# Gathering edge blocks once, and an earlier logit chain, in the graph passes of a two-layer GNN kernel

**Trace summary.** The page is one execution under the profiler, slowest core; times in us unless marked ns, Lnnn a source line. Parts: engine busy times, 40 slices in busy tenths (PEclk is TensorE's granted clock), DMA queues, the critical chain, the costliest instruction groups (busy, mean ns, idle before and its releaser), DMA issues. The chain is left out here.

```text
span 7845.9 us, 105393 instructions
## 1 busy us (share of the span) xinstructions
PE 5030.0 (64%) x21871; PEld 3584.3 (46%) x21873; DVE 3963.9 (51%) x11254; ACT 1173.2 (15%) x3527; POOL 4408.9 (56%) x4638
## 2 busy tenths in 40 slices
PE   2454554433334896777774778775677774489996
PEld 2444444433333554444443444443444442477875
DVE  9533333211114214777776677777577776811012
ACT  5111111000000221000003000003000002222221
POOL 9277777577774002777771777772677773022221
PEclk9766666555556787777777777777778776599998
DMA  0334343222221003656663565563565664155656
GB/s 9 105 131 133 129 133 120 76 77 80 77 80 38 8 0 126 190 182 191 189 187 104 181 190 185 186 189 96 185 190 184 188 190 141 38 164 172 181 171 198
DMA packets 613008, 1058.18 MB, mean 135 GB/s; under 512 B 195797, under 2 KB 364956, under 8 KB 612764
## 3 DMA queue, kind: packets, MB, share of 16 engines
q1 hardware_dynamic: 422592, 605.82, 23.3%
q0 software_dynamic: 183808, 443.70, 19.9%
q10 hardware_dynamic: 6364, 6.40, 0.2%
HBM read 913.69 MB, written 140.93 MB: 134 GB/s over the span
## 5 line engine op out<-in xcount | busy, mean ns | idle before, releaser
L1493 POOL DMA_INDIRECT x<-gat_rows,gat_pass_index x2496 | 2375.7, 952 | 830.3 <-issue 726.9
L1905 PE MATMUL gat_pass_sum<-gat_pass_msg,gat_pass_onehot 128*128 128x264 f32 x4992 | 2050.5, 534 | 525.3 <-DVE gat_pass_msg L1563 351.6
L535 POOL DMA_INDIRECT gcn_pass_rows<-gcn_rows,gcn_pass_index x1664 | 1574.0, 946 | 651.0 <-issue 457.1
L1905 PEld LDWEIGHTS gat_pass_sum<-gat_pass_msg,gat_pass_onehot 128*128 128x128 f32 x4992 | 1020.6, 241 | 1157.5 <-DVE acc L1552 620.1
L699 PE MATMUL gcn_pass_sum<-gcn_pass_rows,gcn_pass_onehot 128*128 128x128 f32 (+1 forms) x3328 | 767.8, 425 | 1204.4 <-DMA gcn_pass_rows<-gcn_rows,gcn_pass_index 1204.4
L699 PEld LDWEIGHTS gcn_pass_sum<-gcn_pass_rows,gcn_pass_onehot 128*128 128x128 f32 x3328 | 722.2, 329 | 1251.7 <-issue 1138.6
L656 DVE TENSOR_TENSOR acc<-acc,gcn_pass_sum 128x128 f32 (+1 forms) x1664 | 423.5, 255 | 1540.2 <-PE gcn_pass_sum L699 1356.6
L1552 DVE TENSOR_TENSOR acc<-acc,gat_pass_sum 128x264 f32 x2496 | 1049.1, 420 | 185.0 <-issue 123.2
L1563 DVE TENSOR_TENSOR gat_pass_msg<-x,gat_pass_weight 128x512 f32<-128x512 f32 x1248 | 838.9, 672 | 61.9 <-issue 61.7
L2448 DVE TENSOR_SCALAR moe_xe<-moe_x,moe_scale,moe_shift 128x256 f32<-128x256 f32 x112 | 55.7, 539 | 794.9 <-DMA moe_w<-in_L_ffn_W_dram 784.3
L2395 POOL DMA_INDIRECT slot_rows<-moe_y,moe_target x112 | 110.1, 983 | 596.2 <-DVEq L2458 577.4
(11 more groups left out here) (394 smaller groups left out, 5604.0 us busy)
## 6 DMA issues: line engine op xcount, KB each, us to landing
gat_pass_onehot<-hot SPq DMA_DIRECT2D x156, 1024.0 KB
moe_w<-in_L_ffn_W_dram SPq DMA_DIRECT2D x112, 1024.0 KB
gat_pass_hot_t<-hot_t SPq DMA_DIRECT2D x156, 512.0 KB
hot<-gcn_pass_onehot SPq DMA_DIRECT2D x104, 512.0 KB, 3.4
gcn_pass_onehot<-hot SPq DMA_DIRECT2D x104, 512.0 KB
x<-gat_rows,gat_pass_index POOLq DMA_INDIRECT x2496
gcn_pass_rows<-gcn_rows,gcn_pass_index POOLq DMA_INDIRECT x1664
hot_t<-gcn_pass_turned_sb SPq DMA_DIRECT2D x104, 256.0 KB, 2.1
```

The costliest lines, as they stand in the source:

```text
L535: pool.indirect_dma_start(slots[:, h, j, :], None, table, bass.IndirectOffsetOnAxis(ap=index[:, h, j:j + 1], axis=0))\
L1493: pool.indirect_dma_start(rows[:, s // 2, s % 2 * HALF + j, :], None, table, bass.IndirectOffsetOnAxis(ap=index[:, s, j:j + 1], axis=0))\
L1905: pe.matmul(sums[k % 4][:, 0:MW], onehot[:, s, k, :], msg[:, (2 * s + k // HALF) % RING, k % HALF, :], start=True, stop=True).then_inc(sum ...
```

**Timings so far.**

| what | value |
| --- | --- |
| median of three runs | 7836.94 us (7834.14 to 7841.62) |
| the profiled execution's own time | 7848.53 us |
| its span in the profile | 7845.9 us |
| busy: PE, DVE, ACT, POOL | 5030.0, 3963.9, 1173.2, 4408.9 us |
| POOL gathers in GAT passes (L1493) | 2496 |
| POOL gathers in GCN passes (L535) | 1664 |

**Computes.**

```python
# GCN, twice (widths 128 and 64)
norm = dinv[src] * dinv[dst]
agg = segment_sum(h[src] * norm[:, None], dst) + h * (dinv * dinv)[:, None]

# GAT, three times (4 heads of 64), self-loops appended to src and dst
e = leaky_relu(al_s[src] + al_d[dst], 0.2)
ee = exp(e - segment_max(e, dst)[dst])
alpha = ee / (segment_sum(ee, dst)[dst] + 1e-16)
out = segment_sum(alpha[:, :, None] * h[src], dst)
```

**Modification.** Rows are now gathered by block: 784 gathers a pass (98 steps of 8) into a ring of 48 row slots, and an item finds its block's slot in a register. Tables made in the edge preparation say which step must have landed before an item step (`need_of`), how many items must be done before a slot is gathered again (`free_of`), and each item's slot and tile (`item_of`). GpSimd reports a step as landed after it has issued half of the next one.

```diff
+BSTEPS = -(-KT // (2 * HALF)) * 2
+RB = 6 * HALF
+def gather_blocks(pool, net, table, slots, index, gathered, indexed, go, landed, freed):
+    def row(s, j):
+        pool.indirect_dma_start(slots[:, s * HALF + j, :], None, table,
+                                bass.IndirectOffsetOnAxis(ap=index[:, s, j:j + 1], axis=0)).then_inc(gathered[s], 16)
+    def step(q, s, turn, first=False):
+        if not first:
+            pool.wait_ge(freed, pool.value_load(net.free_of[0:1, bass.ds(q, 1)], min_val=1, max_val=NIP))
+            pool.sem_inc(go, 1)
+        pool.wait_ge(indexed, q + 1)
+        pool.sem_inc(go, 1)
+        for j in range(HALF // 2):
+            row(s, j)
+        if not (first and s == 0):
+            pool.wait_ge(gathered[(s - 1) % 6], (turn if s else turn - 1) * P + P)
+            pool.sem_inc(landed, 1)
+        for j in range(HALF // 2, HALF):
+            row(s, j)
...
```

In the GCN passes TensorE loads eight slots per step and waits on `landed`:

```diff
-                    pe.wait_ge(gathered[s], turn * P + P)
+                    pe.load(slot, net.flat_items[:, bass.ds(q * SUP, HALF)])
+                    pe.wait_ge(landed, pe.value_load(net.need_of[0:1, bass.ds(q, 1)], min_val=1, max_val=BSTEPS))
+                    pe.sem_inc(reached, 1)
...
-                        pe.matmul(sums[j % 4][:, 0:width], onehot[:, s, j, :], rows[:, s, j, :],
+                        at = pe.snap(slot[j], min_val=0, max_val=RB - 1) * width
+                        pe.matmul(sums[j % 4][:, 0:width], onehot[:, s, j, :], flat_rows[:, bass.ds(at, width)],
```

In the GAT passes a product takes one item where it took two, ScalarE picks the logit columns item by item and writes the exponentials straight into one of two PSUM banks (VectorE copied them there before), and the logits read the picked columns:

```diff
-                def hold_weights(b, s):
-                    dve.wait_ge(raised, b + 1)
-                    ch.mark(dve.tensor_copy(weight, tails[:, :, 0:HEADS]))
...
+                def multiply(b, m, k):
+                    row = flat_rows[:, bass.ds(dve.snap(slot[k % HALF], min_val=0, max_val=RB - 1) * GW, D)]
+                    out = msg[:, (2 * m + k // HALF) % RING, k % HALF, 0:D]
+                    dve.tensor_tensor(out.rearrange("p (h f) -> p h f", f=HID), row.rearrange("p (h f) -> p h f", f=HID),
+                                      over(weight[m % 2][:, k, :], HID), ALU.mult).then_inc(ready, 1)
+                def load_items(b, u):
+                    dve.load(slot + tile[u * HALF:(u + 1) * HALF],
+                             net.flat_items[:, bass.ds(b * (2 * SUP) + u * SUP, SUP)])
...
                 def pick(b, s, turn):
+                    act.wait_ge(landed, act.value_load(net.need_of[0:1, bass.ds(b * 2 + 1, 1)], min_val=1,
+                                                       max_val=BSTEPS))
+                    act.sem_inc(reached, 1)
                     for u in range(2):
-                        act.wait_ge(gathered[2 * s + u], turn * P + P)
-                    act.activation(cols[:].rearrange("p h k -> p k h"), rows[:, s, :, D:GW], ACT.Copy)\
-                        .then_inc(picked, 1)
+                        act.load(slot, net.flat_items[:, bass.ds((b * 2 + u) * SUP, HALF)])
+                        for j in range(HALF):
+                            at = act.snap(slot[j], min_val=0, max_val=RB - 1) * GW + D
+                            last = act.activation(cols[:, :, u * HALF + j], flat_rows[:, bass.ds(at, HEADS)], ACT.Copy)
+                    last.then_inc(picked, 1)
...
+                    act.activation(weight[n], diff[:, 0:SUP], ACT.Exp).then_inc(raised, 1)
+                    act.activation(tails[:, :, 0:HEADS], diff[:, 0:SUP], ACT.Exp).then_inc(kept, 1)
```

More of the change, by code:

```diff
@@ L59 @@
 AX = mybir.AxisListType.X
+assert BSTEPS % 6 == 2 and BSTEPS * HALF <= KP and NIP - (NT - 1) <= BSTEPS * HALF and NIP <= 18 * RB
 assert NS * SUP == NIP and NS % RING == 1 and NIP % P == P // 2
@@ L357, in _ @@
                     ch.mark(dve.tensor_copy(ends[:, :, n, :], dst_f[:, :, at:at + 1].broadcast_to([P, KC, HEADS])))
-                ch.link(dve.tensor_copy(item_b[:], item_f[:]))
+                ch.link(dve.tensor_copy(item_b[:], item_f))
                 dve.sem_inc(root, 1)
-                for n in range(6):
+                for n in range(4):
                     what, s = n // 2, n % 2
@@ L458, in _ @@
                 pe.wait_ge(root, 4)
-                for n in range(6):
-                    rows_of, s = (src_f, dst_f, last_f)[n // 2], n % 2
+                for n in range(4):
+                    rows_of, s = (dst_f, last_f)[n // 2], n % 2
                     in_item_order(pe, bank[n], s, lambda c: rows_of[:, c, :], item_f).then_inc(pe_done, 1)
@@ L480, in _ @@
                     mm.then_inc(masked, 1)
+                pe.wait_ge(root, 6)
+                for s in range(2):
+                    mm = pe.matmul(bank[4 + s][0:1, 0:IC], net.ones[0:17, 0:1], past[:, s * IC:(s + 1) * IC],
+                                   start=True, stop=True)
+                mm.then_inc(ringed, 1)
 ITEM_HALVES = (slice(0, 4 * P), slice(4 * P, NIP))
@@ L541, in gather_rows @@
         turn(i, False)
+def gather_blocks(pool, net, table, slots, index, gathered, indexed, go, landed, freed):
[15 more added lines that the diff above has]
+            row(s, j)
+    for s in range(6):
+        step(s, s, 0, first=True)
+    with pool.Fori(1, BSTEPS // 6) as i:
+        for s in range(6):
+            step(i * 6 + s, s, i)
+    for s in range(2):
+        step(BSTEPS - 2 + s, s, BSTEPS // 6)
+    pool.wait_ge(gathered[1], (BSTEPS // 6) * P + P)
+    pool.sem_inc(landed, 1)
 def index_step(act, columns, index, gathered, indexed, q, h, turn):
@@ L555, in gcn_pass @@
     with Stage(nc, name) as st:
-        index = st.sb("index", [P, DEPTH, HALF], I32)
-        rows, onehot = st.sb("rows", [P, DEPTH, HALF, width]), st.sb("onehot", [P, DEPTH, HALF, P])
+        index = st.sb("index", [P, 6, HALF], I32)
+        rows, onehot = st.sb("rows", [P, RB, width]), st.sb("onehot", [P, DEPTH, HALF, P])
         sums = st.banks(4, "sum")
-        gathered = [st.sem(f"gathered{h}") for h in range(DEPTH)]
+        gathered = [st.sem(f"gathered{h}") for h in range(6)]
+        landed, reached = st.sem("landed"), st.sem("reached")
         indexed, go, summed, added, begun = (st.sem(x) for x in ("indexed", "go", "summed", "added", "begun"))
@@ L574, in _ @@
             def _(pool):
-                gather_rows(pool, table, rows, net.src_of, index, gathered, indexed, go, summed,
-                            lambda q: (q - DEPTH + 1) * HALF, own_index=False)
+                gather_blocks(pool, net, table, rows, index, gathered, indexed, go, landed, summed)
             @block.sync
@@ L622, in number @@
                 def number(q, h, turn):
-                    index_step(act, net.src_of, index, gathered, indexed, q, h, turn)
-                for h in range(DEPTH):
+                    index_step(act, net.src_col, index, gathered, indexed, q, h, turn)
+                for h in range(6):
                     number(h, h, 0)
-                if make:
+                if not make:
+                    with act.Fori(1, BSTEPS // 6) as i:
+                        for h in range(6):
+                            number(i * 6 + h, h, i)
+                    for h in range(2):
+                        number(BSTEPS - 2 + h, h, BSTEPS // 6)
+                else:
                     for s in range(DEPTH):
                         copy_turned(s, s, 0)
[L630 to L635, removed]
+                    with act.Fori(0, 7) as i:
+                        for k in range(12):
+                            number(i * 12 + 6 + k, k % 6, i * 2 + 1 + k // 6)
+                            copy_turned(i * 12 + 4 + k, k % DEPTH, i * 3 + 1 + k // DEPTH)
+                    for q in range(90, BSTEPS):
+                        number(q, q % 6, q // 6)
+                        copy_turned(q - 2, (q - 2) % DEPTH, (q - 2) // DEPTH)
+                    for q in range(BSTEPS - 2, STEPS):
+                        copy_turned(q, q % DEPTH, q // DEPTH)
             @block.vector
@@ L688, in turn_over @@
                         mm.then_inc(turned, 1)
+                slot = [pe.alloc_register(f"{name}_s{j}") for j in range(HALF)]
+                flat_rows = rows[:].rearrange("p n w -> p (n w)")
                 def sum_up(q, s, turn, fresh=False):
-                    pe.wait_ge(gathered[s], turn * P + P)
+                    pe.load(slot, net.flat_items[:, bass.ds(q * SUP, HALF)])
+                    pe.wait_ge(landed, pe.value_load(net.need_of[0:1, bass.ds(q, 1)], min_val=1, max_val=BSTEPS))
+                    pe.sem_inc(reached, 1)
                     if make:
@@ L1486, in _ @@
             def _(pool):
[L1487 to L1503, removed]
+                gather_blocks(pool, net, table, rows, index, gathered, indexed, go, landed, ready)
             @block.sync
@@ L1543, in _ @@
                 tile = [dve.alloc_register(f"{name}_t{j}") for j in range(SUP)]
-                marks = 13
+                slot = [dve.alloc_register(f"{name}_s{j}") for j in range(HALF)]
+                marks = 12
                 def add(b, k, first=False):
@@ L1678, in superstep @@
```

(43 more changed lines are left out.)

213 lines of the change are left out of this document (121 added, 92 removed).

**Forecast.** GpSimd's gathers were taken to set the pace, VectorE coming as close in attention. From 7837 us, minus 100 (convolution), minus 95 (attention), plus 10 (edge preparation): about 7650 us, range 7550 to 7790.

**After the run.** New time over old: 1.082, so slower.

The changed kernel takes 8479.83 us (median of 4 runs, 8473.41 to 8499.52), the kernel before 7839.28 us beside it: a ratio of 1.082, 95% interval 1.0799 to 1.0841. It is 8.2% slower, where a gain of 2.4% was forecast. The profiled span is 8497.8 us.

A forecast was written before the change was run, and what follows sets the result against it.

The forecast's parts named there:

- 1.25 us for a gather: GpSimd in the second convolution pass and attention passes: one gather leaves every 1.25 us, 0.95 busy and 0.30 issue.
- 100 us saved in the two convolution passes: Two convolution passes: 48 of 832 gathers fewer saves 60 us a pass, less 10 us overhead, so 50 us each.
- The 10 us a pass allowed for GpSimd's register loads: GpSimd, each step of 8 rows: a register load and a wait for the step before, 98 x 0.1 us a pass.
- 18.8 us a superstep: VectorE in the attention passes: products, register loads and loop's turn sum to 18.8 us before any wait; GpSimd also 18.8.
- I expect about 19.4 us: Attention superstep with waits and sixteen picks ahead of the scan, against 20.0 us before: 0.6 x 156 = 95 us saved.
- The forecast's own way to a slower kernel: Sixteen picks and register loads ahead of the scan stall VectorE and PE: 21.7 us a superstep, about 8010 us; slower 0.13.
- the 2.3 us of the forecast: Attention superstep's head: one pick of 0.31 us becomes sixteen small ones, at least 16 x 0.145 = 2.3 us.

**Why the prediction was wrong.**

**The main cause.** In the attention passes the chain that runs in turn through VectorE, ScalarE and TensorE became longer than GpSimd's gathers, and it sets the time now. By the distances between the exponentials of successive supersteps, one took 20.2 us on average before, when GpSimd held it to the 20.0 us of sixteen gathers, and 25.0 us after (23.68 us in the one whose trace is read here). Before, ScalarE waited 145 times for gathered rows ahead of its picks (909.7 us in all); after, it waited so 22 times (109.2 us), and GpSimd waits 792.1 us for slots. Two parts of the change made the chain longer, and four kernels tell them apart:

| | gathers by item | gathers by block |
| --- | --- | --- |
| order inside a superstep as before | 7839.28 us | 8096.63 us (247 more) |
| chain at the superstep's head | 8051.83 us (212 more) | 8479.83 us (641 more) |

Each is compared with the kernel before as run beside it (7839.28 to 7849.94 us). The two weight banks and the loops of six are in all of them but the kernel before, so either part may hold a share of theirs. The order alone costs 212 us, of which 158 us lie in the attention passes by its trace. Block gathers alone cost 247 us net: they save 122 us in the convolution passes and lose 341 us in the attention passes. Together they cost 641 us, 182 us more than the two added (212 + 247 = 459).

**GpSimd's pace and the gathers saved.** The forecast took 1.25 us for a gather and 100 us saved in the two convolution passes. Right: 81 gathers in 100 us of the second convolution pass before and after, 80 in an attention pass before, and 122 us saved. The 10 us a pass allowed for GpSimd's register loads weren't needed there.

**VectorE's work.** The forecast gave 18.8 us a superstep: 16.6 us of busy time, 1.7 us of register loads, 0.5 us at the loop's turn. Near, but 1.1 us of busy time too high: VectorE was busy 15.46 us in the superstep of 23.68 us, and two loads of sixteen registers paused it 0.93 and 0.94 us.

**The step that failed: "I expect about 19.4 us".** It left 0.6 us a superstep for all waits. Measured in the superstep of 23.68 us: VectorE waits 2.48 us for the transposition, 2.12 us for the look-ups and 1.40 us for the peaks. That is 6.0 us. A sum of one engine's busy times and pauses was taken for the length of a chain of three engines. The trace of the kernel before already held more than 0.6 us: in its superstep of 18.13 us VectorE, busy for 15.12 us, waited 1.96 us for the transposition. The new order gave VectorE each step of the chain soon after the one before it, and TensorE, in order too, did the look-ups behind a transposition that waited for ScalarE. With the look-ups ahead of the transposition only 97 us came back, as the scan then waited longer.

**The picks.** The forecast's own way to a slower kernel named the right place, the sixteen picks in front of the scan, but priced it at 21.7 us a superstep and gave it a chance of 0.13. The copies took 2.15 us, near the 2.3 us of the forecast; with ScalarE's register loads, for which the forecast had no term, it was 4 us from the end of ScalarE's previous work to the last pick. One pick from a constant tile, with the chain at the superstep's head, brought the kernel from 8479.83 to 8122.66 us. With the old order the same edit changed nothing that can be told (8096.63 us with the picks, 247 us above the kernel before; 8086.16 us without, 249 us above). So the picks cost 357 us only because the order puts them on the path; that goes far to explain why the two parts together cost more than their sum.

**What wasn't thought of: the source numbers.** ScalarE copies a step's source numbers two supersteps ahead by the item's count. Late in a pass the blocks needed lie up to six steps behind that count, and the copy waits for gathers that wait for slots. The last twelve supersteps of a pass took 317 to 325 us, where before they took 240 us (distances between the exponentials in the timeline). Copied one superstep ahead from superstep 30 on, they took 283 to 290 us and the kernel 8355.33 us, 124 us less.

**What stays open.** Of the 341 us that block gathers cost in the attention passes in the old order, about 120 us lie in the last twelve supersteps of the passes (277 to 284 us against 240 us, three times). For the rest no run isolates a cause. The trace of one superstep of 20.73 us points at the register loads: against the 18.13 us before, VectorE's pauses at its register loads are 1.5 us longer (1.29 and 0.66 us against 0.41 us), its busy time with sixteen products in place of eight 0.5 us, its wait for the transposition 0.4 us. The two weight banks were not tried alone. Nor is it settled what the lower clock costs. It falls behind the pause at the head and stays at 0.50 for some 13 of the 23.68 us; but with one pick from a constant tile 357 us came back while the granted clock between 3200 and 3900 us only rose from 0.70 to 0.73, which speaks against the clock as the main cause. With half of the sums' columns the kernel still took 8370.58 us, but at 0.50 throughout. The Trainium skill, "TensorE: Matmul & The Clock Gate", Part 1, says that the throttled state is the default and that activity releases it; the fall behind the pause agrees with that: from 3520.60 to 3521.60 us TensorE's busy time was 0.00, and from 3523.60 us the clock is 0.50.

**What to carry to other kernels.**

When the engine that sets the pace is made 6% faster, look at how far the next limit is, as the length of the whole chain and not as one engine's busy time: here a superstep could take 18.1 us and a loop's turn 3.0 us more, once in three, so by this estimate 19.1 us on average under a pace of 20.0 us. Steps of a chain that pass between engines need other work between them; put one behind another at the head of a loop, each engine waits for the last one in turn. A small piece of work is free or costs 357 us by where it stands, so test the order and the work apart.

**What the runs showed of the hardware.**

Where a load of sixteen registers stands, VectorE paused 0.93 us in the changed kernel, and 1.29 and 0.66 us with the old order. Eight copies of 128x4 took ScalarE 1.07 us, where one copy of 128x64 had taken 0.31 us, so that addressing item by item costs more than the copies' size suggests. GpSimd's value load and waits between gathers cost nothing visible in the convolution passes (81 gathers in 100 us before and after).

The granted clock can stay low while TensorE is busy. In the kernel with one pick and the chain at the superstep's head, a window of 8 us:

```profile
3510.00:3518.00 8.00, 8.00 (x21) 5.29 (x22) 5.61 (x20) 0.00 (x0) 6.17 (x7) 0.50 0.37 94
```

TensorE is shown busy in all of 8 us, and the clock is 0.50 in all of them. By the section of the Trainium skill named above, sustained activity lifts it; in these 8 us it did not, so the busy share of the trace alone didn't tell when. The loop's turn on VectorE, 3.04 us in the kernel before, agrees with "Runtime: NRT & Kernel Launch", Instruction fetch mechanics, in the Trainium skill, by which a taken branch out of the loaded pages has to wait for its instructions; no run here tells this from other causes of the pause.
